# Three first-layer tiles of the first expert computed in two parts, and its first weight quarters rounded one round sooner

### Which function is being tuned?

```python
xn = rmsnorm(x, norm_gamma)
sn = rmsnorm(slot_embeds, slot_norm_gamma)
logits = jnp.einsum('bnd,esd->bnes', xn, sn)
dispatch = jax.nn.softmax(logits, axis=1)
combine = jax.nn.softmax(logits.reshape(b, n, e * s), axis=-1)
slots = jnp.einsum('bnd,bnes->besd', xn, dispatch)
h = jnp.einsum('besd,edh->besh', slots, w1) + b1[None, :, None, :]
h = jax.nn.gelu(h, approximate=False)
eo = jnp.einsum('besh,ehd->besd', h, w2) + b2[None, :, None, :]
out = jnp.einsum('bmd,bnm->bnd', eo.reshape(b, e * s, DIM), combine)
```

### What does the change do?

TensorE computes tiles 0 and 1 of expert 0 for images 0 to 2 (384 columns) ahead of the slots of dispatch round 6, and tile 2 for the same images after round 6. The fourth image's 128 columns of the three tiles follow as matmuls of their own, and then come the slots of round 7. On ScalarE the first two weight quarters are rounded at the end of round 4 in place of round 5, with other waits ahead of them. Names: `IT` is 8 rounds, `C` 2, `G` 4, `W` 512, `P` 128, `AHEAD` 3.

```diff
+            def hidden_three(g, j):
+                if j % 2 == 0:
+                    pe.wait_ge(w1_split, g * E * (J // 2) + j // 2 + 3)
+                k, jj = j // 2, slice(j % 2 * P, (j % 2 + 1) * P)
+                for c in range(C):
+                    s = slice(c * W, c * W + W - P)
+                    mm3(bank(j)[:, 0:W - P], w1_hi[:, k, c, jj], w1_lo[:, k, c, jj],
+                        slot_hi[:, 0, s], slot_lo[:, 0, s], c == 0, False, shared=True)
+            def hidden_fourth(g, j):
+                k, jj = j // 2, slice(j % 2 * P, (j % 2 + 1) * P)
+                for c in range(C):
+                    s = slice(c * W + W - P, (c + 1) * W)
+                    m = mm3(bank(j)[:, W - P:W], w1_hi[:, k, c, jj], w1_lo[:, k, c, jj],
+                            slot_hi[:, 0, s], slot_lo[:, 0, s], False, c == C - 1, shared=True)
+                m.then_inc(hidden_ready, 1)
...
                 for i in range(IT - 1):
+                    if i == IT - 2:
+                        pe.wait_ge(slots_split, (g * IT + IT - 3) * C)
+                        pe.wait_ge(lsb_ready, (g + 1) * IT * R)
+                        hidden_three(g, 0)
+                        hidden_three(g, 1)
                     disp_slots(g, i)
...
+                pe.wait_ge(dT_exp, (g + 1) * IT * 2)
+                hidden_three(g, 2)
                 pe.wait_ge(slots_split, (g * IT + IT - 1) * C)
-                pe.wait_ge(dT_exp, (g + 1) * IT * 2)
-                hidden(g, 0, 0)
-                hidden(g, 0, 1)
+                for j in range(AHEAD):
+                    hidden_fourth(g, j)
                 disp_slots(g, IT - 1)
-                for j in range(2, AHEAD):
-                    hidden(g, 0, j)
...
                     if i == IT - 2:
+                        act.wait_ge(cexp_ready, (g * G + G - 1) * R)
                         round_w1(g, 0, 2)
                     if i == IT - 3:
                         disp_cexp(g, G - 2, [1])
-                        act.wait_ge(y_split, (g + 1) * G)
-                        act.wait_ge(lT_ready, (g + 1) * IT * 2)
-                        act.wait_ge(cexp_ready, (g * G + G - 1) * R)
-                        round_w1(g, 0, 0)
-                        round_w1(g, 0, 1)
...
                     if i == 2 or i == 4:
                         disp_cexp(g, i // 2, [0])
+                    if i == IT - 4:
+                        act.wait_ge(yT_ready, (g + 1) * G)
+                        act.wait_ge(lT_ready, (g * IT + IT - 2) * 2)
+                        act.wait_ge(cexp_ready, (g * G + G - 2) * R + 1)
+                        round_w1(g, 0, 0)
+                        round_w1(g, 0, 1)
```

### What does the profiler show before the change?

The page is one execution under the profiler, slowest core; times in us unless marked ns, Lnnn a source line. Parts: engine busy times, 40 slices in busy tenths (PEclk is TensorE's granted clock), DMA queues, the critical chain, the costliest instruction groups (busy, mean ns, idle before and its releaser), DMA issues.

```text
span 1430.5 us, 24620 instructions
## 1 busy us (share of the span) xinstructions
PE 1309.8 (92%) x8205; PEld 1155.5 (81%) x8205; DVE 1005.5 (70%) x1919; ACT 829.2 (58%) x1659; POOL 392.9 (27%) x315
## 2 busy tenths in 40 slices
PE   5877979999998889999999798999999788999998
PEld 4766768898897668888898676888889676888888
DVE  6777968768747886778767796777785797444433
ACT  3145866556535776556545677566553587655542
POOL 0002125444202114445301213344410211544420
PEclk9989999999999999999999999999999999999999
DMA  4000024343200013434200003434400001333310
GB/s 156 23 1 1 1 64 147 106 128 113 60 30 1 1 30 125 127 112 135 88 8 24 1 1 107 132 110 120 129 22 31 1 1 45 111 95 99 96 41 30
DMA packets 90385, 94.81 MB, mean 66 GB/s; under 512 B 6804, under 2 KB 82120, under 8 KB 90312
## 3 DMA queue, kind: packets, MB, share of 16 engines
q1 hardware_dynamic: 90312, 93.90, 21.2%
HBM read 86.03 MB, written 4.21 MB: 63 GB/s over the span
## 4 chain that ended last, share of the span: by engine, by line
PE 71%; DVE 15%; ACT 8%; issue 3%; DMA 1%; SPq 1%; DVEq 0%; ACTq 0%
PE ps L492 22%; PE ps L494 21%; PE ps L493 21%; PE ps L497 5%; DVE d_lo L1220 2%; PE ps L511 2%; ACT dT L1034 1%; ACT d_hi L865 1%; DVE tmx L1540 1%; DVE cmx L1531 1%; DVE slot_lo L1571 1%; DVE dT L1556 1%; DVE yT_lo L1220 1%; ACT cexp L1020 1%; DMA xrow<-in_x_dram 1%
## 5 line engine op out<-in xcount | busy, mean ns | idle before, releaser
L492 PE MATMUL ps<-w_hi,hT_lo 128*128 128x256 f32 x1024 | 293.8, 287 | 2.4 <-DVE hT_lo L1220 1.6
L494 PE MATMUL ps<-w_hi,hT_hi 128*128 128x256 f32 x1024 | 289.6, 283 | 0.0
L493 PE MATMUL ps<-w_lo,hT_hi 128*128 128x256 f32 x1024 | 289.2, 282 | 0.0
L443 POOL TENSOR_TENSOR w_lo<-w_in,w_hi 128x512 fp32r<-128x512 f32 x128 | 165.0, 1290 | 294.9 <-ACT w_hi L865 294.9
L1062 ACT ACTIVATE ps<-ps,b1T 128x512 f32<-128x512 f32 x256 | 168.0, 656 | 127.7 <-PE ps L494 127.7
L448 POOL TENSOR_TENSOR w_lo<-w_in,w_hi 128x512 fp32r<-128x512 f32 x128 | 165.8, 1295 | 241.3 <-DVE w_hi L1585 241.3
L1220 DVE TENSOR_TENSOR hT_lo<-ps,hT_hi 128x512 fp32r<-128x512 f32 x256 | 173.9, 687 | 82.5 <-ACT hT_hi L865 73.6
L492 PEld LDWEIGHTS ps<-w_hi,hT_lo 128*128 128x128 f32 x1024 | 195.1, 191 | 26.5 <-DVE eo_f L1592 11.1
L492 PE MATMUL ps<-slot_hi,w_lo 128*128 (+1 forms) x512 | 204.7, 400 | 1.0 <-DVE slot_lo L1571 1.0
L493 PEld LDWEIGHTS ps<-w_lo,hT_hi 128*128 128x128 f32 x1024 | 195.4, 191 | 9.2
L494 PE MATMUL ps<-slot_hi,w_hi 128*128 (+1 forms) x512 | 202.8, 396 | 0.0
(11 more groups left out here) (279 smaller groups left out, 2835.9 us busy)
## 6 DMA issues: line engine op xcount, KB each, us to landing
w_in<-in_L_ffn_w_dram SPq DMA_DIRECT2D x256, 256.0 KB, 2.8
xrow<-in_x_dram SPq DMA_DIRECT2D x14, 768.0 KB, 4.8
b_b<-in_L_ffn_b_dram SPq DMA_DIRECT2D x32, 128.0 KB, 3.1
out_dram<-hres SPq DMA_DIRECT2D x16, 256.0 KB, 2.0
gray<-gray SPq DMA_DIRECT2D x28, 112.0 KB, 2.5
x_p<-in_x_dram SPq DMA_DIRECT2D x2, 768.0 KB, 4.7
sn_n<-n_L_ffn_slot_embeds_dram SPq DMA_DIRECT2D x1, 1024.0 KB, 9.3
gray<-gray SPq DMA_DIRECT2D x28, 15.0 KB, 2.1
```

The lines of the kernel that those rows point to most:

```text
L443: nc.gpsimd.tensor_tensor(w1_lo[:, q, :, :], w1_in[:, q % 2, :, :], w1_hi[:, q, :, :].bitcast(f32), ALU.subtract).then_inc(w1_split, 1)
L492: nc.tensor.matmul(o, w_lo, x_hi, start=first, stop=False, skip_group_check=shared)
L493: nc.tensor.matmul(o, w_hi, x_lo, start=False, stop=False, skip_group_check=shared)
L494: return nc.tensor.matmul(o, w_hi, x_hi, start=False, stop=last, skip_group_check=shared)
```

### How long did it take before?

| what | value |
|---|---|
| median of 3 runs | 1435.8 us |
| lowest, highest | 1434.37, 1440.45 us |
| the profiled execution's own time | 1432.4 us |
| span of the profiled execution | 1430.5 us |
| mean granted clock of TensorE | 0.975 |
| TensorE matmul busy (PE) | 1309.8 us, 92% |
| VectorE busy (DVE) | 1005.5 us, 70% |
| ScalarE busy (ACT) | 829.2 us, 58% |
| GpSimd busy (POOL) | 392.9 us, 27% |
| chain that ended last, by engine | PE 71%, DVE 15%, ACT 8%, issue 3% |

### What did the forecast say?

The prediction took a chain through VectorE and ScalarE, not TensorE, as the bound at each group's dispatch end. It summed 1435.8 - 1.2 (TensorE time let through) + 0.4 (roundings) = 1435.0 us, between 1431.0 and 1438.5.

### What happened to the run time?

About level: a run takes 0.48% less time than it did.

| | before | after |
|---|---|---|
| median of 19 runs | 1435.8 us | 1429.39 us |
| lowest, highest | 1429.78, 1441.25 us | 1425.31, 1431.62 us |
| ratio after to before, 95% interval | | 0.9952 [0.9937, 0.9967] |
| span of the profiled execution | 1430.5 us | 1429.5 us |
| its own time | 1432.4 us | 1431.36 us |

The kernel is 6.9 us faster (1435.8 x 0.0048; interval 4.7 to 9.0 us).

The account below looks back on a forecast made before the run.

Parts of the forecast that it names:

- charged the roundings 0.1 us a group: ScalarE, round 5: two weight roundings now ahead of slot_hi, with slack before the next d_hi; cost 0.4 us in all.
- The chain through VectorE: End of each group's dispatch: last transposes, d_hi, d_lo, maximum, two cexp, table load, gelu, hT_hi, hT_lo, then second-layer matmul.
- way to a slower time: ScalarE: earlier roundings delay d_hi and the whole chain by about 1 us in each of four groups, giving 1439 us.
- TensorE not the bound: End of each group's dispatch: a VectorE and ScalarE chain bounds; TensorE idles 2.48 us for d_lo, 3.59 us for scaled dT.
- 1.2 us over the four groups: First second-layer matmul: of about a microsecond freed on TensorE, at most 0.43 us passes in a group like the second.
- nothing in the first group: First group: the first second-layer matmul already waited 0.80 us for hT_lo, so none of TensorE's freed time passes through.
- The price of the split matmuls: Behind the last transposes: 18 matmuls of 128 columns at 0.13 to 0.24 us each, so 2.3 to 4.4 us.

### Why was the prediction wrong?

**The main cause, which the prediction missed.** The change is 6.9 us faster (ratio 0.9952 [0.9937, 0.9967]) because rounding the first two weight quarters one round sooner moves GpSimd's two weight remainders, 2.5 us of work, away from two operations of VectorE, tneg and tdl of the last dispatch round (a negated maximum and a shift worked out from it). They hold four columns and stand in the chain that sets when the last dispatch transposes can start. Under GpSimd's work they took 0.82 and 1.21 us; without it 0.16 us each. That is 1.71 us in each of four groups, 6.8 us. That the sum comes so close to the measured 6.9 us is partly luck: TensorE's clock behind this chain added up to 0.85 us in a group and took up to 2.9 us in another. The cause itself is shown from three sides. With the sooner roundings alone, and TensorE as before, the kernel took 1431.06 us against 1436.71 (ratio 0.9949). With only one wait added to the kernel before, so that GpSimd starts after tdl, it took 1431.42 us (ratio 0.9967). With GpSimd put back on top of the two operations in the changed kernel, it took 1437.49 us (ratio 1.0006 [0.9987, 1.0025]).

**The step that failed.** The prediction charged the roundings 0.1 us a group on ScalarE and stopped there. That charge held: d_hi, the operation behind them, started 1.21 us behind the transposes that it reads, in place of 1.13 us. But the prediction did not follow the roundings to the engine that waits for them, GpSimd, nor ask which operations of VectorE lie under GpSimd's work before and after. The chain through VectorE was taken as a fixed length, though two rows of it, five and seven times as long as in most other rounds for the same four columns, stood in the trace. So the term that should have been 1.7 us of gain a group was put at nothing. The prediction's way to a slower time went wrong in the same place: it feared that the roundings would delay d_hi, and with it the chain, by 1 us.

**TensorE not the bound: right.** The prediction said that VectorE and ScalarE bound this stretch and that TensorE's freed time would hardly pass through, 1.2 us over the four groups. With TensorE's work split as in the change, but the roundings in their old place and so the first two tiles behind the slots of round 6, the kernel was no faster (ratio 1.0016 [0.9995, 1.0037]), so not even the 1.2 us showed; its first second-layer matmul waited 2.52 us for hT_lo, and in two of the four groups the clock fell to 0.50 and 0.55 behind that wait. In the changed kernel that wait is 2.52 us in the two groups that kept the clock, and with the roundings alone it is 0.46 us: the microseconds that the split saves on TensorE became a wait. The prediction's "nothing in the first group" did not hold for the stretch up to that matmul, which the split alone shortened by 0.86 us, since the last transposes ran at full clock.

**The price of the split matmuls: right in bounds.** Matmuls of 128 columns followed each other every 0.11 us at full clock and every 0.21 us at half clock, a little below the 0.13 to 0.24 us that was taken from the transposes.

**The clock: not asked.** Before, TensorE stood still for 3.59 us in the first group, its granted clock fell to 0.50, which is 1.2 of 2.4 GHz, and the eight last transposes took 1.94 us (1.26 to 1.54 us in the other groups). In the changed kernel that idle time is 1.89 us, with the sooner roundings alone it is 0.56 us, and the transposes take 1.09 us in both. So part of each group's gain is the clock, as a consequence of the shorter chain: with GpSimd put back on top of tneg and tdl in the changed kernel, its stretch grew by 2.63 us, 1.80 us for tneg and tdl and 0.85 us for the slower transposes. Filling the idle stretch ahead of the last transposes, without the sooner roundings, also kept them at 1.09 us, without a gain in the time.

**What stays open.** In two of the four groups of the profiled execution after, the clock fell behind the last transposes all the same; the slots of round 7 ended late, VectorE rounded the second-layer weights late, and the first second-layer matmul waited 0.66 us for their remainder. That cost back up to 2.9 us in a group (22.23 against 19.35 us). Why those groups and not the others was not tried. Whether the split of TensorE's work adds to the roundings or costs is open too: the whole change and the roundings alone gave the same ratio (0.9952 and 0.9949), but in the profiled executions every group took longer with the whole change, counted from round 6's transposes to the start of its last hT_lo (196.09, 195.42, 197.71 and 193.91 us against 195.16, 195.35, 195.25 and 192.53 us).

### What carries over to other kernels?

When a change moves work of one engine, follow it to the engine that is released by it, and list what the other engines do under both the old and the new place. Compare an operation's longest duration with its median: a tiny VectorE operation that lasts as long as GpSimd's operation beside it is likely blocked, as tneg and tdl were here, and where it stands on the chain, moving GpSimd's work can be worth more than moving TensorE's: here a start 0.9 us later was worth 4.7 us of the kernel (2.0 to 7.3).

### What did the runs show of the hardware?

VectorE's tneg and tdl, which read two operands in SBUF each, did not slow down by a share under GpSimd's tensor_tensor but lasted until one of its operations ended (0.82 and 0.92 us, 1.20 and 1.21 us, where 0.16 us is usual). One such block still stands in the changed kernel: dtot of an earlier round, also with two operands in SBUF, takes 0.64 us in each group and ends with an operation of GpSimd (first group: 155.89 + 0.64 = 156.53, GpSimd's yd 155.22 + 1.28 = 156.50). What it costs was not tried. slot_lo and d_lo, which read one operand in PSUM and one in SBUF, kept their 1.41 us (for two) and 1.23 us, slot_lo wholly and d_lo partly beside the same GpSimd work. It seems to go both ways: where VectorE's y_lo, with two operands in SBUF, had started first, a remainder took 1.58 us in place of 1.28 us. In the changed kernel with GpSimd put back:

```profile
185.84 0.68 DVE L1254 TENSOR_TENSOR y_lo<-yd,y_hi 128x512 fp32r<-128x512 f32 x1
...
186.07 1.59 POOL L444 TENSOR_TENSOR w_lo<-w_in,w_hi 128x512 fp32r<-128x512 f32 x1 [21.11 <-ACT w_hi L897]
```

The Trainium skill says this in the page "SBUF — State Buffer", section "Who interferes with whom": a VectorE instruction with two SBUF inputs contends with a GpSimd instruction that reads SBUF, one with at most one SBUF input does not (outside the 2-port perf modes), and the port pair that the two engines share is an exclusive lock. By that rule, tneg and tdl are blocked and d_lo is not; the traces agree on all three, with the numbers above.

A pause was enough to let an operation through: with a semaphore wait between GpSimd's operations, one ended at 195.96 and the next began at 196.04, tdl took 0.16 us from 196.01 on, and nothing of the time was lost (ratio 0.995 [0.9927, 0.9973]).
